# An adaLN block with linear attention and a mixture of experts on one core: setup reordered, expert weights prepared in the attention's drain, batch loop written out

## The edit

The bias rows are loaded ahead of wmod and x, and split before the first statistics. The expert weights leave the setup: they are loaded after x, into buffers of the router, transposed by TensorE after drain steps 3 and 4 and copied by ScalarE after drain steps 3 to 6; GpSimd instead of VectorE makes the low parts of the gate, up and shared down weights, from a copy in the buffer of kv, after drain steps 3 to 5. The split of gabo (ga times bo) moves from step 2 to step 3, GpSimd builds its later constants behind step 2, and the loop over batches 1 to 7 is written out on four engines. Written out, the last batch also leaves out the statistics of the padding chunks.

```diff
@@ buffers
-        raw_g, raw_u, raw_d (setup buffers)
+        w_raw = kv[:].rearrange("p a (b d) -> p (a b) d", d=2 * P)
+        def raw_w(part, u):
+            if u < SH and part < 2:
+                return gl[2 + part][:, ts(u, P)]
+            return room[:, ts(part if u == SH else 3 + u, P)]
...
@@ sync
             load(cond_sb[:], cond, c_loaded)
+            for k, b_ in enumerate((bq, bk, bv)):
+                load(bias_row[0:1, ts(k, P)], b_.rearrange("(a n) -> a n", a=1), b_loaded)
             load(wmod_sb[:], wmod, c_loaded)
             load(x_batch(0), x_rows[0], x_loaded[0])
...
-            for raw, we, ws in ((raw_g, eg_w, sg_w), (raw_u, eu_w, su_w)):
-                load(...)                       # also raw_d; then x of batches 1 to 7
+            load(x_batch(1), x_rows[1], x_loaded[1])
             sp.wait_ge(s["gabo_split"], 5)
...
+            for b in range(2, B):
+                load(x_batch(b), x_rows[b], x_loaded[b])
+            for part, we, ws in ((0, eg_w, sg_w), (1, eu_w, su_w)):
+                for u in range(SH):
+                    load(raw_w(part, u), rows[:, u, :], w2_loaded)
+                load(raw_w(part, SH), ws, w2_loaded)
...
@@ gpsimd
+            nc.gpsimd.memset(ones_f[:], 1.0).then_inc(s["const_all"], 1)
+            step(0, 0)
+            step(0, 1)
+            step(0, 2)
             made(nc.gpsimd.memset(pick[:], -MASKED_OUT))
...
-            with pool.Fori(1, B) as b:
+            for b in range(1, B):
                 for c in range(CPB):
                     step(b, c)
             for c in range(CPB):
                 step(B, c)
+                if c == 3:
+                    pool.wait_ge(s["whi_done"], 1)
+                    for k, (lo, hi) in enumerate(((gw_lo, gw_hi), (uw_lo, uw_hi))):
+                        nc.gpsimd.tensor_tensor(lo[:, SH, :], w_raw[:, SH, ts(k, P)], hi[:, SH, :].bitcast(F32),
+                                                ALU.subtract).then_inc(s["wlo_done"], 1)
+                    nc.gpsimd.tensor_tensor(dw_lo[:, SH, :], dw[:, SH, :], dw_hi[:, SH, :].bitcast(F32),
+                                            ALU.subtract).then_inc(s["wlo_done"], 1)
+                if c in (4, 5):
+                    lo, hi = ((gw_lo, gw_hi), (uw_lo, uw_hi))[c - 4]
+                    pool.wait_ge(s["whi_done"], c - 2)
+                    nc.gpsimd.tensor_tensor(lo[:, 0:SH, :], w_raw[:, 0:SH, ts(c - 4, P)], hi[:, 0:SH, :].bitcast(F32),
+                                            ALU.subtract).then_inc(s["wlo_done"], 1)
@@ tensor
             step(0, 1)
-            pe.wait_ge(w2_loaded, 128)
+            pe.wait_ge(r_loaded, 16)
             nc.tensor.transpose(ps_i[:, 384:384 + E], raw_r[:], ident[0:E, 0:E])
-            for bank_, shared, raw in ((ps_c[0], 0, raw_g), (ps_c[1], 1, raw_u), (ps_c[2], 2, raw_d)):
-                for u in range(UNITS):
-                    ...
-                    last = nc.tensor.transpose(dst, src, ident[:])
...
+            for b in range(1, B):                # was pe.Fori(1, B); the same on act and dve
+            def expert_weights(bank_, blocks):
+                for k, (part, u) in enumerate(blocks):
+                    last = nc.tensor.transpose(bank_[:, ts(k, P)], raw_w(part, u), ident[:])
+                last.then_inc(s["wT_ps"], 1)
             for c in range(CPB):
                 step(B, c)
+                if c == 3:
+                    pe.wait_ge(w2_loaded, 16 + 16 * 3 * UNITS)
+                    pe.wait_ge(s["qm_done"], 3 * NCH)
+                    expert_weights(ps_c[0], [(part, SH) for part in range(3)])
+                    expert_weights(ps_c[1], [(0, u) for u in range(SH)])
+                    pe.wait_ge(s["s_read"], 7 * B)
+                    expert_weights(ps_s, [(1, u) for u in range(SH)])
+                if c == 4:
+                    pe.wait_ge(s["norm_done"], NCH)
+                    expert_weights(ps_c[2], [(2, u) for u in range(SH)])
+            pe.wait_ge(s["const_late"], 1)
+            pe.wait_ge(s["whi_done"], 4)
+            pe.wait_ge(s["wlo_done"], 5)
@@ scalar
-            act.wait_ge(s["setup_dve"], 10)      # moved behind xn1(0, 0)
...
-            for hi, bank_, k in ((gw_hi, ps_c[0], 0), (uw_hi, ps_c[1], 1)):
-                ...                              # eight copies of weights; only that of rwT stays
...
             for c in range(CPB):
                 step(B, c)
...
+                if c == 3:
+                    act.wait_ge(s["wT_ps"], 1)
+                    A(w_raw[:, SH, :], ps_c[0][:, 0:2 * P], ACT.Copy)
+                    A(dw[:, SH, :], ps_c[0][:, 2 * P:3 * P], ACT.Copy)
+                    A(gw_hi[:, SH, :], ps_c[0][:, 0:P], ACT.Copy)
+                    A(uw_hi[:, SH, :], ps_c[0][:, P:2 * P], ACT.Copy)
+                    A(dw_hi[:, SH, :], ps_c[0][:, 2 * P:3 * P], ACT.Copy).then_inc(s["whi_done"], 1)
+                if c in (4, 5):
+                    bank_, hi = ((ps_c[1], gw_hi), (ps_s, uw_hi))[c - 4]
+                    act.wait_ge(s["wT_ps"], c - 2)
+                    A(w_raw[:, 0:SH, (c - 4) * P:(c - 3) * P], bank_[:].rearrange("p (u d) -> p u d", d=P), ACT.Copy)
+                    A(hi[:, 0:SH, :].rearrange("p u d -> p (u d)"), bank_[:], ACT.Copy).then_inc(s["whi_done"], 1)
+                if c == 6:
+                    act.wait_ge(s["wT_ps"], 4)
+                    A(dw[:, 0:SH, :].rearrange("p u d -> p (u d)"), ps_c[2][:], ACT.Copy).then_inc(s["whi_done"], 1)
@@ vector
-            statistics((0, 1), (ts(0, P), ts(1, P)))     # then cond, then the bias row
+            dve.wait_ge(b_loaded, 48)                    # bias row, then cond, then statistics
+            V.tensor_scalar(bias_row[0:1, 0:2 * P], bias_row[0:1, 0:2 * P], 1.0, None, ALU.add)\
+                .then_inc(s["setup_dve"], 1)
+            split_row(dve, lambda k: bias_parts[32 * k:32 * k + 1, 0:3 * P], bias_row, 1, 3 * P, s["setup_dve"], 1)
...
                 if c == 2:
-                    V.tensor_tensor(gabo[:], g8[:], bo_8[:], ALU.mult)   # and its split: now at c == 3
-                    for hi, lo, bank_, k in ((gw_hi, gw_lo, ps_c[0], 0), (uw_hi, uw_lo, ps_c[1], 1)):
-                        ...                              # four subtractions; that of dw_lo at c == 3 goes too
                     for half, bank_ in enumerate((ps_q, ps_s)):
                         V.tensor_tensor(wo_ga[...], ...)
...
@@ vector, router_op: gl[2] and gl[3] now hold weights first
                 if k in (6, 12):
+                    dve.wait_ge(s["wT_ps"], 1 + k // 6)
                     made(V.tensor_tensor(g(2 + k // 8), g(4), over_e(2 + k // 8), ALU.is_equal))
```

More of the change, by code:

```diff
@@ L89, in adaln_block @@
         wmod_sb = ss("wmod_sb", [P, 6 * D])
-        raw_g = ss("raw_g", [P, UNITS, D])
-        raw_u = ss("raw_u", [P, UNITS, D])
-        raw_d = ss("raw_d", [P, UNITS * P])
         rest = ss("rest", [B, 3 * P])
@@ L101, in sr @@
             return router.enter_context(nc.sbuf_tensor(name, shape, dt))
-        gl = [sr(f"gl{i}", [P, NCH * E]) for i in range(5)]
+        gl = {i: sr(f"gl{i}", [P, NCH * E]) for i in (0, 1, 4, 2, 3)}
         gm = sr("gm", [P, 6, NCH])
@@ L106, in adaln_block @@
         tot = sr("tot", [P, 2 * E])
-        room = sr("room", [P, 6 * P])
+        room = sr("room", [P, 7 * P])
         attention = ctx.enter_context(ExitStack())
@@ L194, in adaln_block @@
         c_loaded = sem("c_loaded")
+        b_loaded = sem("b_loaded")
         w_loaded = sem("w_loaded")
+        r_loaded = sem("r_loaded")
         w2_loaded = sem("w2_loaded")
         out_stored = sem("out_stored")
-        names = """const_ident const_all dve_const gabo_split setup_pe setup_act setup_dve
+        names = """wT_ps whi_done wlo_done const_ident const_all const_late dve_const gabo_split setup_pe setup_act setup_dve
             xn_done xnT_done hT_done qkv_done v_done exp_done elu_done kv_done C_done qm_done red_done
@@ L252, in stat_before @@
             if isinstance(pair, int):
-                return sum(2 if p < 4 or p > NCH // 2 else 4 for p in range(pair))
+                return sum(2 if p < 4 or p >= NCH // 2 else 4 for p in range(pair))
             return 4 * pair - 8
@@ L286, in _ @@
             load(cond_sb[:], cond, c_loaded)
+            for k, b_ in enumerate((bq, bk, bv)):
+                load(bias_row[0:1, ts(k, P)], b_.rearrange("(a n) -> a n", a=1), b_loaded)
             load(wmod_sb[:], wmod, c_loaded)
             load(x_batch(0), x_rows[0], x_loaded[0])
-            for k, (w, b_) in enumerate(((wq, bq), (wk, bk), (wv, bv))):
+            for k, w in enumerate((wq, wk, wv)):
                 load(w_qkv[:, ts(k, P)], w, w_loaded)
-                load(bias_row[0:1, ts(k, P)], b_.rearrange("(a n) -> a n", a=1), w_loaded)
             load(w_o[:], wo, w_loaded)
             load(bo_8[:], bo.rearrange("(a n) -> a n", a=1).to_broadcast([B, P]), w_loaded)
-            load(raw_r[:], gate_w, w2_loaded)
```

(98 more changed lines are left out.)

## The program it belongs to

```python
mod = (silu(c) @ wmod).reshape(8, 6, 1, 128)          # sa, ca, ga, sb, cb, gb
ga, gb = sign(ga) * max(|ga|, 0.25), sign(gb) * max(|gb|, 0.25)
h = layernorm(x) * (1 + ca) + sa
x = x + ga * linear_attention(h)                      # 16 heads of 8, causal scan over the 1024 rows
h = layernorm(x) * (1 + cb) + sb
x = x + gb * ffn(h)

def linear_attention(h):
    q, k, v = elu(h @ Wq + bq) + 1, elu(h @ Wk + bk) + 1, h @ Wv + bv
    # s += k_i v_i^T ; z += k_i ; value_i = q_i s / (q_i z + 1e-6), for each head, row after row
    return values @ Wo + bo

def ffn(h):                                           # 8 experts of 64, two chosen by row, one shared of 128
    scores = sigmoid(h @ gate_w.T + lb_bias); topw, topi = top_k(scores, 2)   # topw normed by its sum
    for e in range(8):
        m = topi == e
        wmean = (topw * m).sum() / max(m.sum(), 1)    # one number per expert, over ALL rows
        out += where(m.any(-1), mlp_e(h) * wmean, 0)
    return out + shared_mlp(h)
```

## Baseline

| what | value |
|---|---|
| median of 3 runs | 540.95 us (539.57 to 541.61) |
| profiled execution, its own time / span | 540.34 us / 538.6 us |
| busy share PE, DVE, ACT, POOL | 92%, 81%, 62%, 45% |
| chain that ended last | PE 76%, issue 7%, POOL 6%, ACT 4%, DVE 4%, DMA 1% |
| mean granted TensorE clock | 0.976 |

### Its profile

How to read it: one execution, slowest core, us unless ns; L and a number is a source line. 1 busy time by engine, 2 the same in 40 slices (tenths; PEclk the granted TensorE clock), 3 DMA queues, 4 the chain that set the end, 5 groups by cost and what they waited for, 6 DMA issues and landing times.

```text
span 538.6 us, 11684 instructions
## 1 busy us (share of the span) xinstructions
PE 496.6 (92%) x2511; PEld 364.0 (68%) x2527; DVE 438.8 (81%) x1119; ACT 336.3 (62%) x929; POOL 241.9 (45%) x349
## 2 busy tenths in 40 slices
PE   2799999999999999999999946699999999999996
PEld 1567677776776777767777634477777777777774
DVE  5889999999999999999999997766666566666664
ACT  1445677777777777777767645265656655665653
POOL 4676787887777878887778832000000000000000
PEclk9999999999999999999999986799999999999999
DMA  7900011101110111011101111000000010100001
GB/s 206 229 2 2 1 41 39 39 0 39 39 39 0 39 39 39 0 39 39 39 0 39 40 41 39 1 19 20 21 19 19 19 38 1 39 19 19 19 21 39
DMA packets 24888, 18.65 MB, mean 35 GB/s; under 512 B 2315, under 2 KB 20646, under 8 KB 24870
## 3 DMA queue, kind: packets, MB, share of 16 engines
q1 hardware_dynamic: 24870, 18.44, 10.9%
HBM read 5.85 MB, written 4.19 MB: 19 GB/s over the span
## 4 chain that ended last, share of the span: by engine, by line
PE 76%; issue 7%; POOL 6%; ACT 4%; DVE 4%; DMA 1%; POOLq 0%; ACTq 0%; SPq 0%; DVEq 0%
PE ps_c L501 15%; PE ps_a L462 7%; POOL kv L379 4%; PE ps_a L461 3%; PE ps_i L556 2%; PE ps_i L524 2%; PE ps_q L609 2%; PE ps_i L609 2%; PE ps_s L639 2%; PE ps_s L511 2%; PE ps_c L504 2%; PE ps_c L639 2%; PE ps_t L609 2%; PE ps_q L610 2%; PE ps_t L611 2%
## 5 line engine op out<-in xcount | busy, mean ns | idle before, releaser
L501 PE MATMUL ps_c<-kv,tri 128*128 128x384 f32 (+1 forms) x384 | 128.1, 454 | 0.0
L379 POOL TENSOR_TENSOR kv<-qk,v_aug 128x1024 f32<-128x1024 f32 x64 | 126.1, 1971 | 3.6 <-DVE qk L935 3.6
L943 DVE TENSOR_TENSOR prod<-ps_c,qk 128x384 f32<-128x384 f32 x192 | 99.3, 545 | 0.7 <-PE ps_c L501 0.5
L1190 DVE TENSOR_TENSOR hid_lo<-hid,hid_hi 128x512 fp32r<-128x512 f32 x78 | 54.1, 693 | 44.7 <-ACT hid_hi L847 43.6
L986 DVE TENSOR_REDUCE red<-prod 128x144 f32<-128x1152 f32 x64 | 85.4, 1334 | 0.0
L501 PEld LDWEIGHTS ps_c<-kv,tri 128*128 128x128 f32 x384 | 64.1, 192 | 30.2 <-issue 11.4
L847 ACT ACTIVATE hid_hi<-hid 128x512 fp32r<-128x512 f32 x80 | 50.7, 633 | 47.8 <-DVE hid L1176 44.6
L462 PE MATMUL ps_a<-w_qkv,hT 128*128 128x384 f32 x128 | 53.1, 497 | 0.0
L737 ACT ACTIVATE xn<-x_all,nmr,rstd 128x128 f32 (+1 forms) x64 | 31.7, 495 | 24.1 <-POOL nmr L365 24.1
L748 ACT ACTIVATE v_aug<-ps_a 128x128 f32<-128x128 f32 x64 | 24.8, 388 | 27.8 <-PE ps_a L462 27.7
L1176 DVE TENSOR_TENSOR hid<-silu_g,ps_i 128x512 f32<-128x512 f32 x40 | 27.4, 686 | 17.0 <-PE ps_i L611 16.3
(11 more groups left out here) (224 smaller groups left out, 1277.3 us busy)
## 6 DMA issues: line engine op xcount, KB each, us to landing
x_all<-in_L_attn_x_dram SPq DMA_DIRECT2D x8, 512.0 KB, 6.9
h_hi<-hi_w SPq DMA_DIRECT2D x16, 256.0 KB, 2.3
h_lo<-lo_w SPq DMA_DIRECT2D x16, 256.0 KB, 2.4
out_dram<-x_all SPq DMA_DIRECT2D x16, 256.0 KB, 2.3
wmod_sb<-in_L_wmod_dram SPq DMA_DIRECT2D x1, 384.0 KB
raw_g<-L_ffn_expert_gate_w_dram SPq DMA_DIRECT2D x1, 256.0 KB
raw_u<-n_L_ffn_expert_up_w_dram SPq DMA_DIRECT2D x1, 256.0 KB
raw_d<-L_ffn_expert_down_w_dram SPq DMA_DIRECT2D x1, 256.0 KB
```

What stands on the lines that cost most here:

```text
L379: nc.gpsimd.tensor_tensor(kv[:, c2 % 2, :].rearrange("p (m h d) -> p m h d", h=HEADS, m=HD), k_b.broadcast_to(shape), v_b.broadcast_to(shape),
L501: last = mm(ps_c[k][:, 0:w], tri[:], kv[:, c3 % 2, k * BANKW:k * BANKW + w], start=True, stop=True)
L943: V.tensor_tensor(prod[:, cols].rearrange("p (m x) -> p m x", x=P), ps_c[k][:, 0:BANKW].rearrange("p (m x) -> p m x", x=P), qk[:, c3 % 4, ...
L1190: V.tensor_tensor(hid_lo[:, j % 2, :], hid[:, j % 2, :], hid_hi[:, j % 2, :].bitcast(F32), ALU.subtract).then_inc(s["lo_done"], 1)
```

## Timing with the edit

Faster: a run takes 2.3% less time than it did.

The kernel took 528.57 us (median of 4 runs, 527.73 to 529.05) against 541.16 us before: a ratio of 0.9768, 95% interval 0.9753 to 0.9784, 12.6 us faster.

A forecast was written before the change was run, and what follows sets the result against it. It took one VectorE-ScalarE chain to bound the setup and VectorE to be tightest in the attention; 3 (setup) + 3 (loop) + 0.5 (padding) - 1 (drain) = 5.5 us saved, so 535.5 us, 8 in 10 between 529 and 541.

The forecast's parts named there:

- 3 us in the setup: Setup: 3.5 us of expert weights goes, 1.5 of the bias split's 3.65 us counted, 2 charged for gabo; net 3 saved.
- 0.5 us of padding statistics: Loop, written out: the padding statistics left out are worth perhaps 0.5 us.
- 1 us lost in the drain: Drain: added work, about 4 us on ScalarE and 4 on GpSimd, mostly waits for VectorE there; 1 us charged.
- the loop term: Batch loop written out: 3 us saved, taken from VectorE's idle time at the turns and in the steady stretch.
- the other terms: Setup 3 us saved, padding statistics 0.5 us saved, drain 1 us lost.
- the tightest engine: Attention: VectorE is the engine that bounds it, busy 36.51 of 38 us.
- one long wait at the turn: Where the loop turns, VectorE idles 0.67 us for ScalarE; seven turns would be 4.7 us.
- upper bound for the loop: Steady stretch: VectorE idles 1.5 us in 38, so writing the loop out can't give over about 10 us.
- the split of gabo in step 3: Setup: moved from where VectorE waited for weights to step 3, where little hides it; 2 us charged.
- The feared side: Drain norms delayed 8 us, gabo eats the setup's gain, code fetch cancels the loop's: 546 us; slower by over 0.5%: 0.12.

## Review

### Why the prediction was right in its direction and wrong in its size

The forecast was 535.5 us, 5.5 us faster, as the sum of 3 us in the setup, 3 us for the loop, 0.5 us of padding statistics and 1 us lost in the drain. It came out 12.6 us faster (528.57 us against 541.16 us). The direction came right by the loop term alone: the other terms, forecast together as 2.5 us saved, came to nothing that the runs resolve.

**The main cause.** The batch loop written out is the whole gain. Written out alone, with setup and weights left as they were, the kernel took 527.83 us against 540.58 us; with everything else of the change and the loop kept, it took 540.25 us. And most of it is ScalarE's loop: that alone written out gave 531.09 us against 541.06 us, 10.0 us, while VectorE's loop alone gave nothing (540.60 us against 540.58 us). TensorE ends a step with the transpose of xn and the matmuls behind it, and begins the next when ScalarE has evicted the transpose as hT. In the loop ScalarE had to execute a register instruction and a separate wait instruction between the end of its last wait and hT, so that hT began 0.57 us after the transpose began instead of 0.43 us; TensorE, whose next instruction in order waits for hT, lost 0.14 us, and a step took 4.43 us instead of 4.29 us. Together with the steps around the turn (4.61 and 4.91 us before, 4.29 and 4.48 after) and one other step (4.47 and 4.19) that makes 1.72 us for a batch, and 12.2 us from the first to the last reduction.

**The loop term, 3 us, is the step that failed.** The loop written out alone was worth 12.8 us. The term went by VectorE: "the tightest engine", busy 36.51 us of 38, with a wait of 0.67 us where the loop turns. The same row of busy times has TensorE at 37.12 of 38 us. VectorE's gaps were not its own but the late hT passed on, by TensorE's q, k, v and ScalarE's exponentials. The waits of the kernel before, from 60 to 275 us, name the link and its number (total us, times, longest):

```profile
PEld ps_a L461 <- ACT hT L799: 9.1, 41, 0.5
DVE qk L935 <- ACT e_qk L751: 7.0, 17, 0.7
```

With ScalarE's loop written out, in the same window:

```profile
PEld ps_a L461 <- ACT hT L799: 2.3, 7, 0.3
```

VectorE's wait for e_qk is no longer listed there; with VectorE's own loop written out it stays, 5.5 us in 17 times. A wait that comes 41 times in some 48 steps, and is short each time, belongs to every step; the forecast went by one long wait at the turn. Waits of under 0.15 us are not listed, so the line shows where the wait is and not what it costs: with ScalarE's waits reordered it falls to 2.3 us as well, and the kernel gained 2.8 us. The forecast's upper bound for the loop, "about 10 us", fell too: it was VectorE's idle time in the steady stretch, but busy times are not pure work. For the same instructions of a batch, TensorE showed 35.28 us busy before and 34.26 after, VectorE 34.67 and 34.34; of the 1.72 us of a batch VectorE's idle time gave 1.39 us and its busy time 0.33.

**Register arithmetic or the turn?** More the arithmetic and the register waits on ScalarE. By the steps of the traces before and after, hT comes 0.13 to 0.14 us later in each of the eight steps of a batch, 1.1 of the 1.72 us; the rest lies in three steps, 0.49 us in the two around the turn and 0.14 us in one other. With all loops kept and only ScalarE's three waits reordered, so that the register instruction came ahead of the last of them, hT came 0.08 us sooner and the kernel took 538.26 us against 541.06 us. The trace of that kernel has the rest of the delay: a wait instruction of its own, 0.06 us ahead of hT. With ScalarE alone written out a batch was 1.29 us shorter: the later hT was gone, and the step behind the turn took 4.46 us instead of 4.91, so a part of ScalarE's share belongs to its turn. TensorE and GpSimd still turned there, and the step ahead of TensorE's turn took 4.47 us instead of 4.29: 0.19 us for each turn, 1.3 us in all (another 0.25 us for each batch lay in two other steps). The Trainium skill, "Advanced Engine Details and Errata", section "Control Flow Timing", puts a compare-and-branch at about 108 ns, which for seven turns would be an estimate of 0.8 us on one engine. TensorE's 0.19 us for each turn has that order, and it is not where most of the 12 us were. The Trainium skill, "Runtime: NRT & Kernel Launch", section "Instruction fetch mechanics", adds a fetch stall when a branch's target lies outside the fetched window. The 0.19 us leave little room for one on TensorE here, and no run measures one.

**The setup, forecast 3 us.** The first reduction came 1.7 us earlier (28.2 against 29.9 us), where kernels with the old setup vary by 2 us (29.1 to 31.1 us in six of them; the two kernels with the new setup have 27.8 and 28.2). The chain lost the weights as expected, but the split of gabo in step 3, charged at 2 us, was underpriced: VectorE was in it from 21.86 to 25.60 us, 3.7 us, and its first operation was held beside GpSimd's kv (timeline after):

```profile
21.63 1.96 POOL L394 TENSOR_TENSOR kv<-qk,v_aug 128x1024 f32<-128x1024 f32 x1 [1.31 <-DVE qk L984]
...
21.86 1.88 DVE L1116 TENSOR_TENSOR gabo<-g,bo 8x128 f32<-8x128 f32 x1
```

Before, in its old place, the split had taken as long, from 17.01 to 20.79 us, but it was hidden there: VectorE waited another 0.20 us for the weights behind it. That time it was its last operation that stood beside kv:

```profile
17.01 0.25 DVE L1059 TENSOR_TENSOR gabo<-g,bo 8x128 f32<-8x128 f32 x1
...
18.60 2.10 POOL L379 TENSOR_TENSOR kv<-qk,v_aug 128x1024 f32<-128x1024 f32 x1
...
18.91 1.88 DVE L213 CAST gabo_p<-rest 8x128 bf16<-8x128 f32 x1
20.99 0.69 DVE L1065 TENSOR_TENSOR gw_lo<-ps_c,gw_hi 128x512 fp32r<-128x512 f32 x1 [0.20 <-ACT rwT L818]
```

**The drain, forecast 1 us lost.** From the last reduction to the matmuls of the first choice it took 17.2 us after against 15.4 before, 1.8 us more. The low parts of the weights stood ahead of the norm factors of the last chunks on GpSimd; this is read from the traces, and no run takes them out alone. After (start, duration, instruction):

```profile
306.21 0.25 DVE L968 BATCH_NORM_AGGREGATE agg<-st 128x2 f32<-128x6 f32 x2
...
306.71 1.38 POOL L459 TENSOR_TENSOR gw_lo<-kv,gw_hi 128x512 fp32r<-128x512 f32 x1 [0.42 <-ACT gw_hi L880]
...
307.00 1.57 DVE L1175 SCALAR_TENSOR_TENSOR gl<-gl 128x448 f32<-128x448 f32 x1
308.05 0.57 POOL L369 TENSOR_TENSOR ve<-agg,eps 128x2 f32<-128x2 f32 x1
```

Before:

```profile
320.06 0.25 DVE L919 BATCH_NORM_AGGREGATE agg<-st 128x2 f32<-128x6 f32 x2
...
320.39 0.48 POOL L354 TENSOR_TENSOR ve<-agg,eps 128x2 f32<-128x2 f32 x1 [1.20 <-DVE agg L919]
...
320.86 0.62 DVE L1133 SCALAR_TENSOR_TENSOR gl<-gl 128x448 f32<-128x448 f32 x1
```

The norm factors began 1.84 us after the start of the aggregates instead of 0.33. Another 0.6 us was lost behind the first choice's matmuls, and why stays open. Setup and drain cancel each other: the change without the loop is worth 0.06% (ratio 0.9994, interval 0.9981 to 1.0007), where the forecast had 2 us, 3 saved and 1 lost. The 0.5 us for the padding statistics did not show: from the first to the last reduction it took 270.5 us with them, in the loop written out alone, and 270.7 us without, in the kernel after.

**The feared side**, that straight-line code costs as much to fetch as it saves, did not show: the packets on the two instruction queues rose from 18 to 45, and the inner batches written out agree within 0.1 us. By its own terms that side, 8 us lost and nothing saved, would have come to about 549 us and not 546 us.

### What to carry to other kernels

Where two engines are both almost full, look for the wait that comes in every step, however short, between them: 41 waits with a total of 9 us weighed more than the one long gap at the loop's turn. In a hardware loop the register and wait instructions in front of an eviction that another engine needs are part of the path; keep them ahead of the wait that ends last, or write that engine's loop out first: ScalarE's alone gave 10.0 us, all four 12.8 us. Work moved into a drain for an engine that is idle on average still stands in front of that engine's part of the closing chain.

### What the runs showed of the hardware that was not expected

A register instruction between ScalarE's last wait and the next ACTIVATE delayed that by 0.07 to 0.08 us (0.57 to 0.49 us behind the transpose with the waits reordered), and a wait instruction of its own by another 0.06 us (0.49 to 0.43 us with ScalarE's loop written out): 0.14 us for the loop's form, in every step. Some VectorE operations took longer while GpSimd ran a product or difference of two tensors, and ended with it or later: the 448-column operation took 1.57 us with GpSimd's 1.38 us subtraction beside it and 0.62 us without that; the 8 x 128 product for gabo took 1.88 us beside GpSimd's kv and ended at 23.74 us, just after kv at 23.59 us, and 0.25 us before the change, away from kv. A cast of 8 x 128 values took 1.88 us beside kv and 0.21 us away from it. The reductions (1.33 us) ran beside kv in nearly every step and were not held, so it does not hit all VectorE operations; which ones was not tried.
